# Alternating score products, affines on VectorE and a reordered expert stage in a four-block kernel

## The diff under test

- Start: the transfers of the identity come first; the tap products move from GpSimd to VectorE in two parts; the dt product comes ahead of the B and C product, and softplus's small part is wholly on VectorE. The convolution's two halves get a bank and a semaphore each, so tanh and the product after it go by halves.
- Layers: `affine_rows` is a `tensor_scalar` on VectorE where it was an Identity activation on ScalarE (only its lines of after are shown). The score products alternate between the row halves 0 to 63 and 64 to 127. In the list, the gate product now stands behind `mix_states`.
- Experts: gelu reads PSUM with the bias, one expert at a time (`up_home` spreads the experts over two banks); the additions on VectorE are gone. The first four experts are weighed by ScalarE and summed by TensorE (`gather`) on top of the picked bias; the other four stay on VectorE. One operation fewer chooses the expert.
- The tables of steps are new throughout (cut here), and the fillers: 2 and 4 fewer in the first stage, 18 instead of 24 in `FILL_AT`.

```diff
-LAYER_TIME = 16.62
...
+LAYER_TIME = 17.87
...
 LAYER_STEPS = (
...
-    (7.69, 14.73, "mix"), (7.86, 15.25, "gate"), (8.01, 15.22, "mix_states"), (8.53, 15.25, "gate_rows"),
...
-    (15.25, 21.44, "gelu"), (17.36, 21.48, "up"), (17.60, 22.42, "down"))
...
+    (13.86, 19.73, "mask"), (13.94, 17.60, "spread_k"), (14.13, 19.35, "mix"), (14.19, 19.43, "mix_states"),
+    (14.37, 19.00, "value_rows"), (14.38, 19.35, "spread_q"), (14.51, 20.35, "gate"), (16.12, 19.83, "token_k"),
...
+    (20.21, 26.03, "turn2"), (20.49, 28.96, "unit2"), (20.51, 29.26, "up"), (20.52, 28.57, "square2"),
+    (20.57, 30.53, "down"), (20.71, 30.67, "rows2"), (22.55, 33.85, "gelu"))
...
 EXPERT_STEPS = (
-    (1.02, 5.12, "square1"), (1.48, 6.94, "final"), (1.79, 8.26, "square_x"), (2.13, 9.99, "turn_x"),
-    (2.63, 8.48, "unit_x"), (3.59, 8.95, "exps"), (3.99, 10.03, "rows_x"), (4.37, 9.22, "shift"),
-    (4.54, 10.08, "logits"), (4.61, 10.17, "hidden0"), (4.70, 10.66, "lift0"), (6.26, 10.80, "choose"),
-    (6.26, 11.75, "hidden1"), (6.54, 11.92, "turn_c"), (7.06, 10.45, "gelu0"), (7.30, 10.66, "rows_c"),
-    (7.50, 13.31, "lift1"), (9.01, 14.04, "gelu1"), (9.18, 14.15, "pick0"), (9.28, 13.69, "down0"),
-    (9.87, 14.16, "bias_c"), (10.06, 18.47, "down1"), (10.23, 14.50, "pick1"), (10.23, 17.60, "keep_c"),
-    (13.70, 16.37, "out_norm"))
-FOLD_STEPS = ((2.60, 1), (2.70, 2), (8.70, 3))
+    (4.98, 34.51, "final"), (4.99, 36.27, "turn_x"), (8.17, 35.13, "unit_x"), (9.20, 41.90, "logits"),
+    (9.22, 17.38, "square1"), (9.55, 40.92, "square_x"), (14.90, 43.12, "exps"), (14.91, 47.45, "rows_x"),
+    (15.75, 42.22, "shift"), (16.60, 43.67, "hidden0"), (18.27, 48.50, "down0"), (19.60, 48.12, "hidden1"),
+    (34.71, 46.67, "choose"), (37.06, 51.80, "turn_c"), (38.71, 48.28, "gelu0"), (41.42, 109.59, "down1"),
+    (43.18, 50.49, "pick"), (43.30, 109.60, "gelu1"), (44.69, 110.27, "bias_c"), (45.71, 110.60, "gather"),
+    (45.93, 110.19, "rows_c"), (48.23, 119.28, "weigh"), (48.46, 110.18, "picked"), (48.47, 110.61, "out_mean"),
+    (48.90, 118.24, "out_norm"))
...
 FILL = {
-    "start": 9, "a_norm": 1, "a_rows": 2, "skip": 8, "y_out": 1, "turn_b": 10, "routes": 0, "turn_l": 7, "load_r": 6,
+    "start": 9, "a_norm": 1, "skip": 4, "y_out": 1, "turn_b": 10, "routes": 0, "turn_l": 7, "load_r": 6,
...
 FILL_AT = {
-    ("turn_b", -1, 1): 1, ("leaf_sum", -1, 0): 2, ("leaf_sum", -1, 1): 2, ("load_r", -1, 0): 2,
-    ("load_r", -1, 1): 3, ("turn1", 0, 0): 2, ("keys", 0, 0): 2, ("turn_k", 0, 0): 2, ("scores", 0, 0): 2,
-    ("keys", 0, 1): 2, ("turn_y", 0, 1): 2, ("keys", 1, 1): 2}
+    ("turn_b", -1, 0): 2, ("turn_b", -1, 1): 1, ("leaf_sum", -1, 0): 2, ("leaf_sum", -1, 1): 2, ("turn1", 0, 0): 6,
+    ("keys", 0, 0): 1, ("out", 3, 1): 2, ("turn_x", 4, 0): 2}
...
             sync.dma_start(X[:, :, 0:D], x.rearrange("(t p) d -> p t d", p=P)).then_inc(x_in, 16)
+            sync.dma_start(Cs[:, CS["ident"]], const[:, CS["ident"]]).then_inc(ident_in, 16)
             first = slice(WA["x"].start, WA["dskip"].stop)
             sync.dma_start(Wa[:, first], wa[:, first]).then_inc(wx_in, 16)
-            sync.dma_start(Wt[0:RANK, :], wt).then_inc(wt_in, 16)
-            head, tail = slice(0, CS["centre"].stop), slice(CS["centre"].stop, CS_W)
-            sync.dma_start(Cs[:, head], const[:, head]).then_inc(ident_in, 16)
             sync.dma_start(Wa[:, WA["tap"]], wa[:, WA["tap"]]).then_inc(tap_in, 16)
-            sync.dma_start(Cb[0:1, :], cb).then_inc(cb_in, 16)
             sync.dma_start(Wa[:, WA["z"]], wa[:, WA["z"]]).then_inc(wz_in, 16)
+            head, tail = slice(CS["quarter"].start, CS["centre"].stop), slice(CS["centre"].stop, CS_W)
+            sync.dma_start(Cs[:, head], const[:, head]).then_inc(head_in, 16)
...
-            pool.wait_ge(tap_in, 16)
-            taps = "p (k c) -> p k c"
-            pool.tensor_tensor(Wk.rearrange(taps, k=TAPS), Wa[:, WA["x"]].unsqueeze(1).broadcast_to((P, TAPS, INNER)),
-                               Wa[:, WA["tap"]].rearrange(taps, k=TAPS), ALU.mult).then_inc(conv_w, 1)
-
-            for h in range(HALVES):
-                pool.wait_ge(hi_ready, h + 1)
-                pool.tensor_tensor(Hi[:, h, :], Ex[:, h, :], Hi[:, h, :], ALU.subtract).then_inc(rest_ready, 1)
-            pool.wait_ge(ident_in, 16)
...
+            act.dma_start(Wt[0:RANK, :], wt).then_inc(wt_in, 16)
+            act.dma_start(Cb[0:1, :], cb).then_inc(cb_in, 16)
...
-            def tanh_of_u():
-                act.wait_ge(conv_done, 1)
-                act.activation(Th.rearrange("p h s -> p (h s)"), bank[4], ACT.Tanh, scale=0.5).then_inc(uz_tanh, 1)
+            for h in range(HALVES):
+                act.wait_ge(conv_done, h + 1)
+                act.activation(Th[:, h, :], bank[4 + 3 * h][:, 0:S], ACT.Tanh, scale=0.5).then_inc(uz_tanh, 1)
...
                     part = int(what[4:])
-                    act.wait_ge(h_lifted[t], part + 1)
-                    rows = Hid[:, t, part * BANK:(part + 1) * BANK]
-                    act.activation(rows, rows, ACT.Gelu).then_inc(h_ready[t], 1)
+                    for e in range(part * PART, (part + 1) * PART):
+                        act.wait_ge(hidden[t], e // 2 + 1)
+                        act.activation(Hid[:, t, tile(e)], up_home(t, e), ACT.Gelu,
+                                       bias=B1t[:, e:e + 1]).then_inc(h_ready[t], 1)
+                if what == "weigh":
+
+                    act.wait_ge(chosen, t + 1)
+                    act.wait_ge(expert_out[t], 1)
+                    for e in range(PART):
+                        act.activation(Weighed[:, t, tile(e)], R[t][:, tile(e)], ACT.Identity,
+                                       scale=oh[:, t, e:e + 1]).then_inc(weighed[t], 1)
...
+            dve.wait_ge(tap_in, 16)
+            taps = "p (k c) -> p k c"
+            for side in range(2):
+                pair = slice(2 * side * INNER, 2 * (side + 1) * INNER)
+                dve.tensor_tensor(Wk[:, pair].rearrange(taps, k=2), Wa[:, WA["x"]].unsqueeze(1).broadcast_to((P, 2, INNER)),
+                                  Wa[:, WA["tap"]][:, pair].rearrange(taps, k=2), ALU.mult).then_inc(conv_w, 1)
+
...
+
                 dve.wait_ge(abs_exp_ln, HALVES + h + 1)
-                dve.tensor_scalar(Hi[:, h, :], Ex[:, h, :], 1.0, -1.0, ALU.add, ALU.add).then_inc(hi_ready, 1)
-            for t in range(TILES):
-                own.put(dve.tensor_scalar(X[:, t, 0:D], X[:, t, 0:D], mean0[:, t, 0:1], None, ALU.subtract))
-            for h in range(HALVES):
-                dve.wait_ge(rest_ready, h + 1)
-                own.put(dve.tensor_tensor(Dt[:, h, :], Dt[:, h, :], Hi[:, h, :], ALU.add))
-            own.settle()
+                dve.tensor_scalar(Hi[:, h, :], Ex[:, h, :], 1.0, -1.0, ALU.add, ALU.add).then_inc(dt_parts[h], 1)
+                dve.wait_ge(dt_parts[h], 2)
...
-            own.put(dve.tensor_tensor(Dtu, Dt, U, ALU.mult))
+            for h in range(HALVES):
+                dve.wait_ge(uz_tanh, h + 1)
+                dve.scalar_tensor_tensor(U[:, h, :], Th[:, h, :], 1.0, bank[4 + 3 * h][:, 0:S], ALU.add, ALU.mult).then_inc(uz_ready, 1)
+                dve.wait_ge(uz_ready, h + 1)
+                dve.wait_ge(dt_ready, h + 1)
+                own.put(dve.tensor_tensor(Dtu[:, h, :], Dt[:, h, :], U[:, h, :], ALU.mult))
             own.settle()
...
+            def affine_rows(turned, done, l, t):
+                dve.wait_ge(turned, nth(l, t))
+                dve.tensor_scalar(Ht[:, t, :], b0[t][:, 0:P], Cs[:, CS["lnc"]][:, 0:1], Cs[:, CS["lnc"]][:, 1:2], ALU.mult,
+                                  ALU.add).then_inc(done, 1)
...
-                if what[:4] == "lift":
-                    part = int(what[4:])
-                    if (t, part) == (0, 0):
...
-                    own_rows = "p (e s) -> p e s"
-                    bias = B1t[:, part * PART:(part + 1) * PART].unsqueeze(2).broadcast_to((P, PART, P))
-                    dve.tensor_tensor(Hid[:, t, part * BANK:(part + 1) * BANK].rearrange(own_rows, s=P),
-                                      (b2, b0)[part][t].rearrange(own_rows, s=P), bias, ALU.add).then_inc(h_lifted[t], 1)
...
+                if what == "pick":
...
                     dve.wait_ge(chosen, t + 1)
-                    for e in ((0, 2, 1, 3), (4, 5, 6, 7))[part]:
-                        y, take, total_rows = (R, b1)[part][t][:, tile(e % PART)], oh[:, t, e:e + 1], T3[:, t, e % 2, :]
...
+                    dve.wait_ge(expert_out[t], PARTS)
+                    for e in range(PART, EXPERTS):
+                        y, take = b1[t][:, tile(e % PART)], oh[:, t, e:e + 1]
+                        if e == PART:
+                            last[t] = own.put(dve.tensor_scalar(T3[:, t, :], y, take, None, ALU.mult))
                         else:
-                            if e == 1:
-                                dve.wait_ge(pick_rows, 2 * t + 2)
-                            else:
```

(84 more changed lines are left out.)

162 lines of the change are left out of this document (81 added, 81 removed), and 3 rows, old and new, of the table TREE_STEPS.

## The program it belongs to

```python
# 1: scan block, 256 channels, 16 states
proj = x @ W_in.T                      # x_s, z, B, C, dt
x_s = silu(conv1d(x_s, conv_w) + conv_b)        # 4 taps
dt = softplus(dt @ W_dt.T + b_dt)
h = exp(dt_t[..., None] * A) * h + dt_t * b_t * u_t   # per step
y = (h @ c_t + u * D) * silu(z)
x = layernorm(x + y @ W_out.T)
# 2: tree of depth 8
ret = leaf_probs(sigmoid(x @ Wq.T @ routers.T)) @ leaf_values @ Wout_w.T + Wout_b
# 3: four layers, 8 heads of 16
x = layer_norm(x) * scale + bias
Q, K = rotate(x @ Wq), rotate(x @ Wk)
att = (Q @ K.T) * decay                # causal
x = x + swish(x @ Wg) * groupnorm(att @ V) @ Wo
x = x + gelu(layer_norm(x) @ W1) @ W2
# 4: experts, E = 8, one of them per token
gate = softmax(x @ Wg + bg); e = argmax(gate)
y = gelu(x @ W1[e] + b1[e]) @ W2[e] + b2[e]
```

## The kernel as it stood

| what | value |
|---|---|
| time, median of 3 runs | 167.09 us (166.88 to 167.31) |
| the profiled execution's own time | 166.57 us |
| span of its slowest core (the others 163.1 to 164.0) | 164.8 us |
| busy: PE, PEld, DVE, ACT, POOL | 89%, 56%, 55%, 46%, 44% |
| chain that ended last: PE, POOL, DVE, ACT | 57%, 13%, 12%, 7% |
| first scan starts at | 19.71 us |
| first turn of the first layer starts at | 68.62 us |
| the experts' first turn (first tile) starts at | 141.35 us |
| mean granted TensorE clock of that core | 0.96 |

### Profiler output for the unedited kernel

The page is one execution under the profiler, slowest core; times in us unless marked ns, Lnnn a source line. Parts: engine busy times, 40 slices in busy tenths (PEclk is TensorE's granted clock), DMA queues, the critical chain, the costliest instruction groups (busy, mean ns, idle before and its releaser), DMA issues.

```text
span 164.8 us, 2800 instructions; the slowest of 8 cores (163.1 to 164.8 us)
## 1 busy us (share of the span) xinstructions
PE 146.6 (89%) x1015; PEld 92.8 (56%) x1015; DVE 90.9 (55%) x240; ACT 75.9 (46%) x237; POOL 72.2 (44%) x105
## 2 busy tenths in 40 slices
PE   7889999999989799999999999898989898889560
PEld 2368544435438265466666666575756665669450
DVE  2276799999945462254434352535325353368763
ACT  3382445556814574253447444455436354382300
POOL 3273068899953603334253353325152535443201
PEclk9986999999999999999999999999999999999755
DMA  4844999991000000000000000000000000000000
GB/s 92 230 146 116 370 259 283 342 336 64 0 2 0 0 4 0 0 0 0 4 0 0 4 0 0 4 4 0 4 0 0 4 0 0 0 0 4 0 16 16
DMA packets 3391, 9.49 MB, mean 58 GB/s; under 512 B 385, under 2 KB 1841, under 8 KB 3122
## 3 DMA queue, kind: packets, MB, share of 16 engines
q1 hardware_dynamic: 3378, 9.31, 18.4%
HBM read 9.15 MB, written 0.16 MB: 57 GB/s over the span
## 4 chain that ended last, share of the span: by engine, by line
PE 57%; POOL 13%; DVE 12%; ACT 7%; issue 4%; DMA 4%; SPq 1%; POOLq 0%; DVEq 0%
PE psum L901 53%; DMA Wa<-wa 4%; POOL Hc L418 4%; ACT Ht L555 3%; POOL hr L457 3%; PE psum L1015 3%; DVE Hs L711 2%; POOL rs L382 2%; POOL Wk L401 1%; DVE T L886 1%; ACT Ys L609 1%; ACT sq L473 1%; DVE Att L814 1%; POOL ex L463 1%; POOL DbuP L427 1%
## 5 line engine op out<-in xcount | busy, mean ns | idle before, releaser
L901 PE MATMUL psum<-idle 128*128 128x512 bf16 (+1 forms) x135 | 40.1, 389 | 1.7 <-DVE idle L656 1.0
L382 POOL TENSOR_TENSOR rs<-ss,mhalf 128x1 f32<-128x1 f32 x28 | 15.3, 549 | 32.0 <-ACT sq L473 31.9
L418 POOL TENSOR_TENSOR Hc<-Hs,Crow 128x512 f32<-128x512 f32 x15 | 18.8, 1268 | 9.9 <-DVE Hs L711 8.4
L901 PE MATMUL psum<-Ht,Wl 128*128 128x128 f32 x112 | 19.8, 300 | 2.0 <-ACT Ht L555 1.1
L457 POOL TENSOR_TENSOR hr<-hv,mhalf 128x8 f32<-128x8 f32 x8 | 13.2, 1647 | 17.5 <-DVE hv L819 17.5
L901 PEld LDWEIGHTS psum<-idle 128*128 128x128 bf16 x135 | 14.0, 106 | 11.5 <-issue 3.3
L511 ACT ACTIVATE psum<-Dt,Aneg 128x255 f32<-128x255 f32 x32 | 14.0, 469 | 12.6 <-DVE Hs L711 9.5
L901 PEld LDWEIGHTS psum<-Ht,Wl 128*128 128x128 f32 x112 | 14.6, 190 | 6.8 <-ACT Ht L555 5.5
L901 PE MATMUL psum<-Hc,Cs 128*128 128x512 f32 x32 | 17.0, 627 | 1.0 <-POOL Hc L418 0.9
L711 DVE TENSOR_TENSOR_SCAN Hs<-psum,Dbu 128x512 f32<-128x512 f32 x12 | 14.2, 1213 | 0.0
L555 ACT ACTIVATE Ht<-psum,Cs 128x128 f32<-128x128 f32 x16 | 7.3, 457 | 11.0 <-PE psum L1015 10.8
(11 more groups left out here) (197 smaller groups left out, 273.5 us busy)
## 6 DMA issues: line engine op xcount, KB each, us to landing
Wl<-wl SPq DMA_DIRECT2D x4, 705.0 KB, 16.8
Wd<-wd SPq DMA_DIRECT2D x1, 1092.0 KB
Crow<-bc_rows SPq DMA_DIRECT2D x1, 1024.0 KB, 10.7
Crow<-bc_rows SPq DMA_DIRECT2D x1, 768.0 KB, 7.6
Cs<-const SPq DMA_DIRECT2D x1, 679.0 KB, 13.4
Wa<-wa SPq DMA_DIRECT2D x1, 512.0 KB, 6.4
Bsb<-bc_rows SPq DMA_DIRECT2D x4, 128.0 KB, 6.6
Wb<-wb SPq DMA_DIRECT2D x1, 384.5 KB, 6.5
```

The lines of the kernel that those rows point to most:

```text
L382: pool.tensor_tensor(rs[:, t:t + 1], ss[:, t:t + 1], mhalf[:, 0:1], ALU.pow).then_inc(done, 1)
L418: pool.tensor_tensor(Hc[n % 2], Hs[n % 3], Crow[:, n:n + 1, :].broadcast_to((P, HALVES, S)), ALU.mult).then_inc(hc_ready, 1)
L901: return pe.matmul(dst, weights, rows, start=start, stop=stop, skip_group_check=shared)
```

## Timing with the edit

Faster: a run takes 3.0% less time than it did.

| | before | after |
|---|---|---|
| time, median | 167.2 us (4 runs, 166.88 to 167.31 and one of 170.66) | 162.04 us (4 runs, 161.91 to 162.16) |
| ratio to before, 95% interval | | 0.9698 [0.9678, 0.9717] |
| profiled execution, its slowest core's span | 166.57, 164.8 us | 162.16, 160.4 us |
| busy: PE, DVE, ACT, POOL | 89, 55, 46, 44% | 91, 57, 45, 43% |

What follows compares the result with a forecast made beforehand. The prediction took a dependency chain mostly through TensorE to bound the kernel. Start 1.5, layers 1.5 and experts 2.0 us sum to 5.0 us, so 167.1 becomes about 162.1 us, range 158.8 to 165.8 us.

Steps and rivals of the forecast that it cites:

- three terms: Whole kernel: start 1.5 us, layers 1.5 us and experts 2.0 us, together 5.0 us off 167.1 us.
- Experts, forecast 2.0 us: Expert stage: about 2 us and about 0.7 us gained, about 0.7 us given back, counted as 2.0 us.
- moving the second tile's first down product ahead of the choice's turn: Experts, TensorE: the first down product no longer waits behind the choice's transpose, so about 2 us leave the path.
- The slow passes that it priced: Second tile's experts: bias and down product at the lower clock level, 1.95 us and 2.08 us for eight passes.
- 0.7 us gained: Experts: the last layer's up product goes ahead of the first expert products, about 0.7 us more.
- 0.7 us given back: Experts: gelu by expert and four weighings load ScalarE, four gather products stand at the end; costs about 0.7 us.
- Start, forecast 1.5 us: Start: taps on VectorE begin the convolution about 1.6 us earlier, half-wise tanh and product save more; counted as 1.5 us.
- Layers, forecast 1.5 us: Layers: sixteen affines on VectorE, 347 ns instead of 457 ns, give at most 1.8 us; counted as 1.5 us after queueing.
- Nearly all on the chain: Layers: nearly all sixteen affines lie on the chain, giving at most 16 x 0.11 = 1.8 us.
- The forecast of 17.6 us for a layer: Layers: each was said to stay at about 17.6 us.
- The rival that the prediction named: VectorE's ready operations queue and fewer fillers lower TensorE's clock in the layers, ending at 169 us; chance of slower 0.09.
- Alternating scores: Layers: alternating score products, with mix_states ahead of the gate product, give back some of the queueing cost; no separate size.

## Looking back

### Why the prediction was right, and where it was not

The time was forecast at 162.1 us and measured at 162.04 us. That the total came out so close is luck: it is a sum of three terms that were each off by 0.8 us or more, one gain was not forecast at all, and the errors cancelled.

**Main cause.** The expert stage gives 3.0 of the 4.5 us between the slowest cores of the two profiles: from its first turn to the last normalisation it shrank from 21.1 to 18.1 us. About 1.4 us of that is clock: before, TensorE idled from 152.5 to 154.6 us, waiting for the choice of the expert, then its granted clock fell to 0.50 on core 0, and the same eight passes took 2.08 us instead of 1.06. Seven fillers put into that gap of the old kernel, and nothing else, brought this stretch to 19.7 us on every core. Another 1.2 us is the stage's own instructions and order: put alone into the old kernel, the new expert stage took 18.5 us on seven cores, where the old one took 19.7 us without the fall of the clock. The last 0.4 us, from 18.5 to 18.1 us, came only in the full change, and only with the affines on VectorE: the new kernel with the affines back on ScalarE took 18.5 us again.

In the time of the whole kernel the clock's part is smaller than 1.4 us. Before, a core that lost nothing in the expert stage ended at 163.8 us, against 164.8 us for the slowest, so without the fall the profile would have been 1.0 us shorter.

**Experts, forecast 2.0 us, measured 3.0 us.** The stage was right, the step was not. The prediction gave about 2 us to moving the second tile's first down product ahead of the choice's turn. With only that undone in the kernel after, the time was 162.44 us: 0.4 us. The slow passes that it priced were the lower clock's, and what kept the level up was that TensorE no longer stood idle there; even with the turn first, the two down products together took 2.02 us.

Two more terms were 0.7 us gained, for the last layer's up product going ahead of the first expert products, and 0.7 us given back, for gelu by expert, four weighings and four gather products. From the second tile's expert turn to the last normalisation, cores that lose nothing to the clock took 12.03 us before and 11.05 us after. The order is 0.4 us of that, so gelu from PSUM, weighing, gathering and the shorter choice together gained about 0.6 us instead of costing 0.7. The time between the two tiles' expert turns fell from 7.67 to 7.06 us; the new stage alone made it 7.48 us, and the rest is the 0.4 us that needs the affines on VectorE. How the 0.6 us divides between gelu, weighing and choice wasn't tried.

**Start, forecast 1.5 us, measured none on the slowest core.** The first failed step is that the convolution would start as soon as the taps were ready and run the 5.40 us of before. The taps were early, 1.3 us of VectorE from 8.9 us, but on five cores TensorE ran at its lower level (1.2 GHz) and started the convolution at 12.48 us. The dt product took 2.08 us there, and 1.13, 1.87 and 1.92 us on the three others, which reached the last state's product, and their end, up to 3.8 us sooner. The 5.40 us were partly the lower level too: five cores of the kernel before took 3.72 us for the same products.

The second failed step is that an earlier first scan is an earlier end of the scan. On the slowest core the first scan did start 0.9 us sooner, but TensorE was then the limit: it made up the chain alone from 7.55 to 29.35 us, with 18 fillers of 4.3 us in it, and VectorE waited 1.01 us for it ahead of its sixth scan. From the first scan to the last state's product took 27.5 us on all cores before and 28.3 to 28.5 us on the five late cores after. Whether fewer fillers there would give the time back, or lose the clock, wasn't tried.

The new start has two fillers fewer ahead of its first products and puts one-row products ahead of the full-height ones. Undoing either alone made it worse (163.8 us both times). Undoing both brought the late cores up at about 10 us, all first scans to 17.93 us or earlier, and the time to 161.37 us. So in these runs the early rise came with both the fillers and the full-height products next behind them, and the change's own start hides its gain on the slowest core. Why each alone is worse than neither is only partly seen: one leaves an idle stretch of 0.91 us, the other keeps 2 us of one-row products.

**Layers, forecast 1.5 us, measured 0.7 us.** The size of the instruction was off: the affine took 409 ns, not 347, so sixteen save 16 x 0.048 = 0.8 us at most, not 1.8. "Nearly all on the chain" was too many as well: the affines' share of the chain before, 3.1% of 164.8 us, is about eleven of them. The forecast of 17.6 us for a layer doesn't fit the rows either: 72.84 us for four is 18.2 us before, and 18.0 us was measured after.

But the mechanism was misread too. With the affines back on ScalarE in the new order the kernel took 167.03 us, as slow as before: the layers took 75.6 us, 3.5 us more than in the full change and 2.8 us more than before. With the affines alone moved to VectorE in the old order it took 173.35 us: the layers grew by 6.1 us. In the places tried, affine and order each lose alone and gain only together, since an affine waits for TensorE's turn and holds up what stands behind it: on ScalarE the copies of keys and values (TensorE then idled 1.27 us for them), on VectorE the gated product. The rival that the prediction named, ready operations behind affines on VectorE, is thus real, and the new order escapes it. Its other half, TensorE at its lower level during the layers, did not come: the granted clock is 9 in all 40 slices of the slowest core.

The Trainium skill, on its page "TensorE: Matmul & The Clock Gate", section "Architectural detail: the array is 16× 32×32, not 1× 128×128", says that ScalarE and VectorE take their instructions strictly first in, first out. The traces agree: the gated product's input was ready at about 85.9 us, the affine ahead of it ran at 86.56 us, and the product only then, at 86.88 us.

**Tree, not forecast, 0.84 us.** By the rows, the first tile's square of x now precedes the second tile's leaf square on ScalarE, so the tile that leads isn't held up; its rows for the layers start to be made 0.72 us sooner. No run changed this order alone.

**Alternating scores.** Forecast as a small help, measured as none: 162.23 us with the old loops, 0.72 us for the eight records against 0.71.

The Trainium skill's page "TensorEngine Tiling (Array Packing)", section "Key Properties", says that different tiles can load weights and multiply in parallel. No gain from it shows here: changing halves at each product leaves the eight records as long as changing once.

### What to carry to other kernels

When an operation moves to another engine, give it a new place in that engine's queue and judge both together; here, over four layers, the new order alone cost 2.8 us, the move alone 6.1 us, and both together gained 0.7. Look at the granted clock behind every idle stretch of TensorE near the end and at matmul durations of all cores at the start: an improvement counts only on the core that is last. An earlier first step gains nothing where another engine is already the chain; follow the chain past it. A sum that hits the total proves none of its terms; stretches between fixed instructions, laid side by side for all runs, test them.

### What the runs showed of the hardware

- In the first 12 us the granted clock of the stretches reads 1.00 on cores 1 and 4 of the kernel after, while the same dt product took 2.08 us on one and 1.13 us on the other. There, durations tell the level and the column doesn't.
- Cores that run the same program rise to the upper level at different times, about 5 us or 13 us in one profile: core 4 has its first scan 3.0 us ahead of core 1 and ends 3.8 us ahead (156.6 and 160.4 us). A level reached early can be lost again: on core 3 the four one-row products at 5.96 us took 1.13 us, where core 1 needed 2.07 us, and its granted clock was 0.50 from 8 to 10 us.
- A tensor_scalar with a multiplication and an addition, both from per-row values, takes 409 ns for 128x128 from PSUM; with a multiplication alone it takes 349 ns.
